# Low-frequency projections: query and key output as one block of 128 columns and a side block of 64, the side block on two halves of the tokens

## What was changed

Instead of two blocks of 96 columns, queries and keys are made as one block of 128 columns (heads 0 to 3, "main") and one of 64 (heads 4 and 5, "side"). The side block of one half of the chunk's tokens goes to PSUM rows 0 to 63 and that of the other half to rows 64 to 127 of the same bank, by two matmuls of 64 columns each. So a chunk has 3 main query units, 2 side query units (512 and 256 tokens wide, for 768 tokens in each half), 1 main key unit (384) and 1 side key unit (192), 9 units in all with the two of values. Evictions read 128 rows each. The staging tiles have 128 rows, and the stores to DRAM are 6 instead of 4 for queries and 6 instead of 4 for keys in a chunk. The tables that place the other work behind the units are renumbered. In the last chunk the order is the first two query units, keys and values, then the rest of the queries, as before.

```diff
-    M = 96
-    MT = HD // M
-    HPM = M // D
+    MAIN = LANES // D
+    SIDE = HD - LANES
...
-    Q_UNITS = [("q", mt, i) for mt in range(MT) for i in range(QN)]
-    KV_UNITS = [("k", mt, 0) for mt in range(MT)] + [("v", 0, i) for i in range(2)]
+    QSIDE, KSIDE = TOK // 2, WIN // 2
+    Q_UNITS = [("q main", i) for i in range(QN)] + [("q side", i) for i in range(2)]
+    KV_UNITS = [("k main", 0), ("k side", 0)] + [("v", i) for i in range(2)]
     UNITS = len(Q_UNITS) + len(KV_UNITS)
-    KV_LOADS = 2 * MT + WT
+    Q_LOADS, KV_LOADS = 6, 6 + WT
     PAIRS0 = QB // 2
 
-    HIGH_BEHIND = {0: ("x", 0), 1: ("h", 0), 3: ("x", 1), 4: ("h", 1), 6: ("x", 2), 8: ("h", 2)}
-    LOW_BEHIND = {0: 0, 4: 1, 8: 2}
-    MAX_BEHIND = (2, 3, 4, 5, 8, 9)
+    HIGH_BEHIND = {0: ("x", 0), 1: ("h", 0), 2: ("x", 1), 4: ("h", 1), 5: ("x", 2), 7: ("h", 2)}
+    LOW_BEHIND = {1: 0, 4: 1, 7: 2}
+    MAX_BEHIND = (2, 3, 4, 5, 7, 8)
     MAX_BEHIND_LAST = ((1, 1, 2, 3, 4, 4), (5, 6, 6, 7, 8, 8))
...
-        q_st = sb("q_st", [M, MT, 2, TOK], f16)
-        k_st = sb("k_st", [M, 2, MT, 2, WIN], f16)
+        q_main, q_side = sb("q_main", [LANES, 2, TOK], f16), sb("q_side", [LANES, 2, QSIDE], f16)
+        k_main, k_side = sb("k_main", [LANES, 2, 2, WIN], f16), sb("k_side", [LANES, 2, 2, KSIDE], f16)
...
+        def halves(s, kind, i):
+
+            if kind == "q main":
+                at = slice(i * BANK, (i + 1) * BANK)
+                return q_main[:, 0, at], q_main[:, 1, at], BANK, 1 / W_UP
+            if kind == "q side":
+                at = slice(i * BANK, min((i + 1) * BANK, QSIDE))
+                return q_side[:, 0, at], q_side[:, 1, at], at.stop - at.start, 1 / W_UP
+            k_st = k_main if kind == "k main" else k_side
+            return k_st[:, s % 2, 0, :], k_st[:, s % 2, 1, :], k_st.shape[3], MEAN
...
-            def save_q(s, mt):
-
-                sp.wait_ge(dve_evac, lows_through(unit_no(s, ("q", mt, QN - 1))))
-                if s < FIRST and mt == 0:
+            def save_q(s):
+
+                sp.wait_ge(dve_evac, lows_through(unit_no(s, ("q main", QN - 1))))
+                if s < FIRST:
                     for row, part in ((0, 0), (D, 0), (2 * D, 1)):
-                        sp.dma_start(q_ring[row:row + D, s, :], q_st[0:D, 0, part, :]).then_inc(q0_in, 16)
+                        sp.dma_start(q_ring[row:row + D, s, :], q_main[0:D, part, :]).then_inc(q0_in, 16)
                 for part in range(2):
-                    dst = q_dram[part, mt * HPM:(mt + 1) * HPM, :, s * TOK:(s + 1) * TOK].rearrange("h d n -> (h d) n")
-                    sp.dma_start(dst, q_st[:, mt, part, :]).then_inc(q_saved, 16)
+                    dst = q_dram[part, 0:MAIN, :, s * TOK:(s + 1) * TOK].rearrange("h d n -> (h d) n")
+                    sp.dma_start(dst, q_main[:, part, :]).then_inc(q_saved, 16)
+
+                sp.wait_ge(dve_evac, lows_through(unit_no(s, ("q side", 1))))
+                for part in range(2):
+                    for half in range(2):
+                        at = s * TOK + half * QSIDE
+                        dst = q_dram[part, MAIN:H, :, at:at + QSIDE].rearrange("h d n -> (h d) n")
+                        sp.dma_start(dst, q_side[half * SIDE:(half + 1) * SIDE, part, :]).then_inc(q_saved, 16)
...
+                    sp.dma_start(k_ring[row:row + D, 0, s * WIN:(s + 1) * WIN], k_main[0:D, s % 2, part, :]).then_inc(k0_in, 16)
+                for part in range(2):
+                    dst = k_dram[part, 0:MAIN, :, s * WIN:(s + 1) * WIN].rearrange("h d n -> (h d) n")
+                    sp.dma_start(dst, k_main[:, s % 2, part, :]).then_inc(kv_saved, 16)
...
+                sp.wait_ge(dve_evac, lows_through(unit_no(s, ("k side", 0))))
+                for part in range(2):
+                    for half in range(2):
+                        at = s * WIN + half * KSIDE
+                        dst = k_dram[part, MAIN:H, :, at:at + KSIDE].rearrange("h d n -> (h d) n")
+                        sp.dma_start(dst, k_side[half * SIDE:(half + 1) * SIDE, s % 2, part, :]).then_inc(kv_saved, 16)
...
-                    col, width = (LQ, BANK) if kind == "q" else (LKV, WIN)
+                    col, of_q = (LQ, True) if kind[0] == "q" else (LKV, False)
+                    src = (h, l) if of_q else (ph_s, pl_s)
+                    if kind == "q main":
+                        parts = [(0, LANES, 0, i * BANK, BANK)]
+                    elif kind == "k main":
+                        parts = [(0, LANES, 0, 0, WIN)]
+                    else:
+                        at, width = (i * BANK, (BANK, QSIDE - BANK)[i]) if of_q else (0, KSIDE)
+                        parts = [(half * SIDE, SIDE, LANES, half * (QSIDE if of_q else KSIDE) + at, width) for half in range(2)]
                     for m, (ct, a, b) in enumerate(terms):
                         if n == 0 and m % 3 == 0:
 
                             pe.wait_ge(xh_done, CT * s + ct + 1)
                             pe.wait_ge(xl_done, CT * s + ct + 1)
-                        moving = (h, l)[b][:, ct, i * BANK:(i + 1) * BANK] if kind == "q" else (ph_s, pl_s)[b][:, ct, :]
-                        last = nc.tensor.matmul(ring_ps[0:M, bank, 0:width], (wh, wl)[a][:, ct, col + mt * M:col + (mt + 1) * M], moving,
-                                                start=m == 0, stop=m == len(terms) - 1)
+                        for row, rows, first, at, width in parts:
+                            last = nc.tensor.matmul(ring_ps[row:row + rows, bank, 0:width], (wh, wl)[a][:, ct, col + first:col + first + rows],
+                                                    src[b][:, ct, at:at + width], start=m == 0, stop=m == len(terms) - 1)
...
-                if s > 0 and kind == "q":
-
-                    act.wait_ge(q_saved, 16 * 2 * MT * s)
+                if s > 0 and kind[0] == "q":
+
+                    act.wait_ge(q_saved, 16 * Q_LOADS * s)
                     act.wait_ge(q0_in, 48 * min(s, FIRST))
-                elif s > 1 and kind != "q":
+                elif s > 1 and kind[0] != "q":
                     act.wait_ge(kv_saved, 16 * KV_LOADS * (s - 1))
                     act.wait_ge(k0_in, 48 * (s - 1))
                     act.wait_ge(v0_in, 16 * (s - 1))
-                if kind == "q":
-                    ins = nc.scalar.mul(q_st[:, mt, 0, i * BANK:(i + 1) * BANK], src[0:M, :], 1 / W_UP)
-                elif kind == "k":
-                    ins = nc.scalar.mul(k_st[:, s % 2, mt, 0, :], src[0:M, 0:WIN], MEAN)
-                elif i == 0:
+                if kind == "v" and i == 0:
                     ins = nc.scalar.mul(v_st[:, s % 2, 0:2, :], src[:, 0:2 * HD].rearrange("p (a n) -> p a n", a=2), MEAN)
+                elif kind == "v":
+                    ins = nc.scalar.mul(v_st[:, s % 2, 2, :], src[:, 0:HD], MEAN)
                 else:
-                    ins = nc.scalar.mul(v_st[:, s % 2, 2, :], src[:, 0:HD], MEAN)
+                    high, _, width, scale = halves(s, kind, i)
+                    ins = nc.scalar.mul(high, src[:, 0:width], scale)
...
             def rest(s, n):
-                kind, mt, i = order(s)[n]
+                kind, i = order(s)[n]
                 u = UNITS * s + n
 
                 dve.wait_ge(act_evac, u + 1)
-                if kind == "q":
-                    at = slice(i * BANK, (i + 1) * BANK)
-                    ins = nc.vector.scalar_tensor_tensor(q_st[:, mt, 1, at], ring_ps[0:M, u % RING, :], 1 / W_UP, q_st[:, mt, 0, at],
-                                                         ALU.mult, ALU.subtract)
-                else:
-                    ins = nc.vector.scalar_tensor_tensor(k_st[:, s % 2, mt, 1, :], ring_ps[0:M, u % RING, 0:WIN], MEAN, k_st[:, s % 2, mt, 0, :],
-                                                         ALU.mult, ALU.subtract)
-                ins.then_inc(dve_evac, 1)
+                high, low, width, scale = halves(s, kind, i)
+                nc.vector.scalar_tensor_tensor(low, ring_ps[:, u % RING, 0:width], scale, high, ALU.mult, ALU.subtract).then_inc(dve_evac, 1)
 
             def read_unit0(s, j):
                 n = PAIRS0 * s + j
```

More of the change, by code:

```diff
@@ L640, in load_x @@
                     sp.dma_start(x_ring[:, s % 2, ct, :], x[ct * LANES:(ct + 1) * LANES, s * TOK:(s + 1) * TOK]).then_inc(x_loaded[s % 2], 16)
-            def save_q(s, mt):
-                sp.wait_ge(dve_evac, lows_through(unit_no(s, ("q", mt, QN - 1))))
-                if s < FIRST and mt == 0:
+            def save_q(s):
+                sp.wait_ge(dve_evac, lows_through(unit_no(s, ("q main", QN - 1))))
+                if s < FIRST:
                     for row, part in ((0, 0), (D, 0), (2 * D, 1)):
-                        sp.dma_start(q_ring[row:row + D, s, :], q_st[0:D, 0, part, :]).then_inc(q0_in, 16)
+                        sp.dma_start(q_ring[row:row + D, s, :], q_main[0:D, part, :]).then_inc(q0_in, 16)
                 for part in range(2):
```

(13 more changed lines are left out.)

## What the kernel has to compute

```python
x = x + attention(_gn(x))           # layer 0: group norm, then high and low attention, half of the channels each
x = x + displaced_blur(_gn(x))      # layer 1
# low-frequency attention, x as (B, H, W, C)
N = Hx * Wx                                                                     # 9216 tokens
q = (x.reshape(Bx, N, C) @ Wl_q).reshape(Bx, N, L_HEADS, HEAD_DIM).transpose(0, 2, 1, 3)
xp = x.reshape(Bx, Hx // WS, WS, Wx // WS, WS, C).mean(axis=(2, 4))
M = Hx // WS * (Wx // WS)                                                       # 2304 keys
kv = (xp.reshape(Bx, M, C) @ Wl_kv).reshape(Bx, M, 2, L_HEADS, HEAD_DIM)
k, v = kv[0], kv[1]                                                             # after the transpose
attn = softmax(einsum('bhnd,bhmd->bhnm', q, k) * SCALE)
out = einsum('bhnm,bhmd->bhnd', attn, v) ... @ Wl_proj + bl_proj
```

## Baseline

| | before |
|---|---|
| median of 3 runs | 1662.27 us (1661.43 to 1742.24) |
| profiled execution, its own time | 1658.86 us |
| its span (core 4, the slowest) | 1656.2 us |
| spans of the low-frequency cores 0, 2, 4, 6 | 1653.6, 1652.5, 1656.2, 1652.7 us |
| TensorE / VectorE / ScalarE / GpSimd busy over the span | 91% / 85% / 73% / 81% |
| first projection matmul starts | 77.8 us |
| last projection eviction starts | 206.7 us |
| first attention matmul starts | 211.7 us |

### Its profile

One profiled execution on the slowest core, in us unless ns is written; L12 is line 12 of the kernel. 1 busy time (PEld: TensorE's weight loads), 2 busy tenths in 40 slices (PEclk: granted clock), 3 DMA queues, 4 the chain that ended last, 5 costly groups with the idle time before them and its releaser, 6 DMA issues. The chain is left out here.

```text
span 1656.2 us, 53042 instructions; the slowest of 8 cores (577.0 to 1656.2 us)
## 1 busy us (share of the span) xinstructions
PE 1512.2 (91%) x23366; PEld 789.4 (48%) x23366; DVE 1404.3 (85%) x1509; ACT 1203.1 (73%) x2194; POOL 1349.3 (81%) x661
## 2 busy tenths in 40 slices
PE   0189978999999999999999999999999999999868
PEld 0056533455544465445455544555544444553228
DVE  7778777999989999999999998999999999996354
ACT  2278456788878888888888878888888878887602
POOL 3256317899999999999999999999999999998700
PEclk9999979999999999999999999999999999999989
DMA  9757388889999899999998999999999999987886
GB/s 296 244 175 230 81 185 169 171 176 191 189 186 200 183 185 185 192 209 189 188 184 183 197 189 188 190 191 187 194 190 187 185 188 188 191 179 161 184 218 148
DMA packets 113208, 312.47 MB, mean 189 GB/s; under 512 B 52074, under 2 KB 64202, under 8 KB 111850
## 3 DMA queue, kind: packets, MB, share of 16 engines
q0 software_dynamic: 40896, 223.36, 67.9%
q1 hardware_dynamic: 70506, 82.98, 18.0%
q10 hardware_dynamic: 1568, 2.66, 0.5%
HBM read 57.81 MB, written 25.88 MB: 51 GB/s over the span
## 5 line engine op out<-in xcount | busy, mean ns | idle before, releaser
L1468 DVE TENSOR_REDUCE part_max<-max_ps 128x1 f32<-128x1024 f32 x945 | 1117.8, 1216 | 115.0 <-PE max_ps L1221 107.6
L1331 ACT ACTIVATE probs<-score_ps 128x512 f32<-128x512 f32 x1944 | 1045.0, 599 | 218.1 <-PE score_ps L1236 215.0
L1404 POOL TENSOR_TENSOR prob_sum<-prob_sum,probs 128x1536 f32<-128x1536 f32 x247 | 959.2, 3883 | 14.1 <-DMA probs<-probs 7.8
L1236 PE MATMUL score_ps<-q_ring,k_ring 98*32 98x512 f16 x7776 | 668.3, 382 | 17.8 <-DMA q_ring<-maxima 15.6
L1221 PE MATMUL max_ps<-k_ring,q_ring 96*32 96x512 f16 (+1 forms) x8400 | 591.1, 360 | 11.5 <-PEq L605 5.7
L1247 PE MATMUL out_ps<-probs,v_ring 128*32 128x384 f32 x5184 | 542.8, 488 | 0.1
L1236 PEld LDWEIGHTS score_ps<-q_ring,k_ring 98*32 98x32 f16 x7776 | 231.8, 96 | 320.5 <-issue 115.0
L1385 POOL DMA_DIRECT2D probs<-probs x284 | 316.6, 1151 | 60.5 <-PE out_ps L1247 56.1
L1221 PEld LDWEIGHTS max_ps<-k_ring,q_ring 96*32 96x32 f16 x8400 | 248.4, 97 | 229.1 <-issue 67.9
L1247 PEld LDWEIGHTS out_ps<-probs,v_ring 128*32 128x32 f32 x5184 | 174.6, 111 | 107.1 <-issue 2.8
L1404 POOL TENSOR_TENSOR prob_sum<-probs 128x1536 f32<-128x1536 f32 x36 | 127.1, 3530 | 17.8 <-issue 17.5
(11 more groups left out here) (142 smaller groups left out, 764.4 us busy)
## 6 DMA issues: line engine op xcount, KB each, us to landing
probs<-probs POOLq DMA_DIRECT2D x284, 768.0 KB, 7.7
x_ring<-x SPq DMA_DIRECT2D x18, 768.0 KB, 7.5
pieces<-x SPq DMA_DIRECT2D x8, 1536.0 KB, 22.7
q_ring<-q_parts SPq DMA_DIRECT2D x96, 96.0 KB, 6.2
q_parts<-q_st SPq DMA_DIRECT2D x24, 288.0 KB, 3.2
attention_out<-o_norm SPq DMA_DIRECT2D x36, 192.0 KB
probs<-attention_out SPq DMA_DIRECT2D x5, 1152.0 KB, 15.1
xb<-x_mine SPq DMA_DIRECT2D x24, 144.0 KB, 4.7
```

The lines of the kernel that those rows point to most:

```text
L1236: last = nc.tensor.matmul(score_ps[strip * D:(strip + 1) * D, n % SCORE_BANKS, :], k_ring[0:3 * D + 2, t // CHUNKS % 2, col:col + D], q_ri ...
L1331: nc.scalar.activation(probs[:, kb % RING, at:at + BANK], score_ps[:, n % SCORE_BANKS, :], ACT.Exp, scale=SCALE).then_inc(drained, 1)
L1404: nc.gpsimd.tensor_tensor(whole, first, slot(t, 2 * pair), ALU.add).then_inc(adds_done, 1)
L1468: nc.vector.tensor_reduce(out, src, AX.X, ALU.max).then_inc(last_read if ends_tile(g) else max_read, 1)
```

## On the chip

The kernel now needs 0.53% less time.

| | before | after |
|---|---|---|
| median | 1661.75 us (7 runs) | 1652.73 us (7 runs) |
| ratio | | 0.9947, 95% interval 0.9930 to 0.9964 |
| span of the profiled execution, cores 0, 2, 4, 6 | 1653.6, 1652.5, 1656.2, 1652.7 us | 1646.3, 1647.6, 1647.2, 1645.3 us |
| projection stage, mean of the four cores | 142.3 us | 134.6 us |
| from the stage's end to the kernel's, mean | 1441.9 us | 1441.2 us |

The kernel is 9 us faster. The stage is counted on each core from ScalarE's table load at its start to the table load of the attention stage (on core 2, 69.01 to 210.50 us before and 71.29 to 205.59 us after). It is 7.7 us shorter, and nothing to speak of changed behind it; that the medians differ by 9.0 us and not by 7.7 lies within the interval of the ratio (6.0 to 11.6 us). A few executions in which one die ran at a lower clock are left out of all ratios here.

What follows compares the result with a forecast made beforehand. The prediction took TensorE to bound the projection stage: 3.7 us saved per chunk, 21.9 us in six, of which 13 us were taken to arrive, so 1662 - 13 = 1649 us, range 1640 to 1662.

Steps and rivals of the forecast that it cites:

- A matmul costs its tokens, and two of 64 columns run side by side: Projection stage: 512-token matmuls start 0.21 to 0.22 us apart whatever columns they fill; disjoint 64-column matmuls overlap, as in attention.
- TensorE sets the pace of the middle chunks: Low-frequency projection stage: TensorE, busy 62.9 of 66 us against VectorE's 56.1, was claimed to set the pace.
- A chunk lasts 22 us, would last 18.3 us without TensorE's 3.7: Projection chunks: at 18.3 us VectorE (18.7) and ScalarE (17.9) have almost no slack, so 13 us come off.
- the forecast's sum: Projection stage: query and key matmuls, by their token costs, save TensorE 3.7 us per chunk, 21.9 us in six.
- Four more stores per chunk lengthen the waits of the evictions: Projection chunks: four more stores each, two of queries, which the next chunk's evictions wait for; no separate size given.
- The way to the slower side: Projection stage: 64-column pairs run one after the other, TensorE's work stays, longer store tail adds about 2 us: 1664 us.

## Looking back

### Why the time came out in the range though the reason was wrong

The measured outcome was 9.0 us less by the medians (ratio 0.9947), against 13 us forecast. The range, 1640 to 1662 us, reached from 22 us saved to nothing saved, so that the time fell into it says little for the reason. The main cause is that the projection stage, 142.3 us long, lost 7.7 us, in two places. In the last chunk of tokens TensorE sets the pace, and there 4.3 us went (26.7 to 22.4 us): 3.6 us by the smaller matmul work, and 0.8 us because TensorE's clock, which in the kernel before had been at 0.50 for some 3 us on two of the four cores (27.5 instead of 25.9 us), did not fall there after the change. With the two 64-column matmuls of a pair issued one after the other, that chunk took 24.3 us at the full clock, against 22.4. In the five chunks before it, 3.3 us went (98.0 to 94.7 us), because a loop over GpSimd in which no matmul stands became shorter: from 19.9 to 18.7 us in most of them. With the pairs issued one after the other, which gave TensorE back 1.5 of the 2.5 us that it had saved in a chunk, they were as short.

- *A matmul costs its tokens, and two of 64 columns run side by side.* Right: nine pairs of 512 tokens started 0.22 us apart and nine of 256 tokens 0.11 us apart. "TensorEngine Tiling (Array Packing)" of the Trainium skill, section "Available Configurations", has an array of 128 rows by 64 columns as two tiles, and these rows agree.
- *TensorE sets the pace of the middle chunks.* This is the step that failed. It was read from a busy share of 62.9 of 66 us. What sets them is a loop over GpSimd: its nine window sums, ScalarE's cast of the pooled tokens and of the next tile, VectorE's work up to the low part of the pooled tokens, for which the next sums wait. GpSimd had only 40.6 of 66 us busy and was passed over for that, but nearly all its idle time was wait inside the loop. The proof is that the changed kernel with only the order of two VectorE instructions exchanged, so that 2.5 us left the loop, went to 0.9911 of the kernel before, its stage from 134.6 to 128.6 us and the first and the last of its five chunks from 18.7 to 16.5 and 16.4 us, TensorE's work unchanged. TensorE was close behind all the same: busy 19.1 us of each 19.9 us chunk before the change. Whether the chunks could have come to 18.7 us with none of its saving, no run shows.
- *A chunk lasts 22 us, would last 18.3 us without TensorE's 3.7, and as VectorE (18.7 us per chunk) and ScalarE would then have almost no slack, 13 of the 21.9 us of six chunks arrive.* The 13 us were taken between nothing and all, and were not added up. The chunk was 19.9 us, as 66 us hold 3.3 chunks and not three, and VectorE was busy 17.0 us in it. Nor was VectorE what held the rest back: relieved of 4 us per chunk it left the changed kernel's chunks at 18.8 us. It was the loop, which let 3.3 us through in the five chunks in which TensorE saved 18 by the forecast's sum; the last chunk gave 3.6 at the same clock, near the 3.7 of the sum.
- *Four more stores per chunk lengthen the waits of the evictions.* Right, though it cost little. The last query store of a chunk landed 3.4 to 4.6 us after VectorE's last part of that chunk's queries in the kernel before, and in the changed kernel 6.1 to 10.4 us in the first four chunks. Before, no first query eviction of a chunk waited for a store; after, 8 of 20 did, for 0.8 to 1.6 us. Mostly ScalarE had that time, since the sums were not done either; on core 0 one chunk took 20.9 us instead of 18.7 by it and by a late load of x, about 0.5 us in the mean of the four cores.
- *The way to the slower side: pairs that do not overlap leave TensorE's work as it was.* They overlap. Issued one after the other, where they overlap in part, they gave 0.9948 of the kernel before, not a slower kernel.

The 1.2 us of a middle chunk lie in the two parts of the loop, the time that GpSimd's sums take and what stands outside them. The changed table, by which the low part of the next chunk's first tile comes after the pooled low part, takes 1.2 us from outside the sums, but is not by itself the reason: alone in the kernel before it made chunks of 20.2 us (the sums grew from 13.5 to 15.1 us), and put back in the changed kernel it left them at 18.8 us (12.4 us of sums). At either setting of the entry the sums are 1.1 to 1.6 us shorter than in the kernel before at the same setting. The timelines say what does this. From the pooled low part to the second tile's low part VectorE works without idle time (cores 0 and 4) in all four kernels, before and after the change with the entry at either setting, so TensorE's pace does not enter. With the next chunk's first low part ahead of the pooled one, this way is 4.79 us in the kernel before and 4.53 us with the change, because the last query part on it is of 256 tokens and takes 0.41 us instead of 0.68. The low part then meets the fourth sum at its start, which takes 2.5 us, where before it had met the third 1.15 us after its start, which took 3.8 us; with it behind the pooled one the way is 6.46 us without and 6.19 us with the change, and where the low part slowed two sums it now slows one. This is read from the traces; no run changed that instruction's length alone. Relieving VectorE in the kernel before shortens the same way, to 3.86 us, and with it the sums (to 12.6 us, chunks of 19.0 us).

### What to carry to other kernels

A busy share near 1 says that an engine has little room, not that the others would follow it down: before counting on its saving, find for one period the chain of instructions that leads back to itself and add it up, the idle engines included. Here the loop took all 19.9 us of a chunk while TensorE was busy 19.1 of them, and a saving forecast at 3.7 us per chunk came with 1.2. Count periods by an instruction that comes once in each, never by dividing a window. And where VectorE and GpSimd both work from SBUF, look where their long instructions meet: the meeting can be moved by a reordering that seems to have nothing to do with it, and a single reordering of the loop (two VectorE instructions exchanged) took 5.7 us off the five middle chunks, where the whole change had taken 3.3. It stopped there because the stores and the load of x came next: a loop that is cut short hands the pace to what stands behind it. Last, a wait for several semaphores is checked against the times of what it names: a store that lands 0.07 us before the instruction starts tells more than the name in the bracket.

### What the runs showed of the hardware that was not expected

- A GpSimd sum of 128x384 took 1.0 us alone, 2.4 to 2.5 us where VectorE's low part (1.75 us, two inputs in SBUF) ran, and 3.8 us once in most middle chunks of the kernel before; the low part in turn took 2.0 to 2.6 us where it met a sum already under way. "SBUF — State Buffer" of the Trainium skill, section "Who interferes with whom", says that a VectorE instruction with two SBUF inputs contends with a GpSimd instruction that reads SBUF, and that the lock on the ports they share is exclusive. The 2.4 us agree with it: on core 0 each such sum, before and after the change, ended 0.85 to 0.87 us after the low part did. The 3.8 us do not follow simply. That sum, too, ended 0.87 us after the low part, but it had begun at 155.88 us, over a microsecond ahead of the low part at 157.03 us, which itself was not lengthened. Why the sum was not done by then stays open.
- Matmuls on other output columns overlap even when they are not issued in turns: nine on the lower 64 columns and then nine on the upper 64 took 3.1 us for 512 tokens, and three of the second nine started together with the last three of the first. In turns the eighteen took 2.0 us.
- With less to do TensorE was more often at its lower clock in the middle chunks: the second of the five had a mean granted clock of 0.92 before and 0.82 after on cores 2, 4 and 6, and on core 0 three of the five had 0.91 after and none before. The three chunks at 0.91 on core 0 took 18.7 us like those at 1.00, as the loop does not wait for TensorE.
